# Edge attention of a graph network: the steps of a group's maximum, the matmuls of the next z and the weighted sums in another order

### What does this kernel compute?

```python
h = relu(layernorm(x))                                   # 6250 nodes x 64
msg_in = concat([h[src], h[dst], edge_attr])             # 206250 edges x 160
messages = silu(msg_in @ W1 + b1) @ W2 + b2
att = softmax(silu(msg_in @ Wa1 + ba1) @ Wa2 + ba2, axis=0)
agg = segment_sum(messages * att, dst, num_segments=6250)
out = x + silu(concat([h, agg]) @ Wu1 + bu1) @ Wu2 + bu2
```

### What was edited?

In DVE's order for a group g, `group_max(g-1)` moves from behind the second quarter's addition to behind the third's, with the first logits now ahead of it. `running_max(g-1)` moves behind the fifth addition, followed by `add_part(g-2)`, which stood at the end of the group before, then `one_hots`, `weighted` and the logits of the last three quarters. On PE all `zmm` of the next group come first, then `spread_max(g-1)` and `sums(g-1)`. On ACT `weights(g-1)` moves from behind the third Silu to behind the fifth, between the two halves of the second one-hot. The last group takes an `add_part` more.

```diff
--- before.py
+++ after.py
@@ -515,14 +515,15 @@
                     act.wait_ge(z_ok, g * NQ + q + 1)
                     nc.scalar.activation(silu_rows(a, q), halves(ps_z[q][:]), ACT.Silu).then_inc(silu_ok, 1)
                     if q == 2:
-                        if g > 0 and not is_last(g):
-                            weights(g - 1, 1 - a)
                         if nxt2 is not None:
                             one_hot_abs(nxt2, a, 0)
                     if q == 3 and nxt2 is not None:
                         one_hot_relu(nxt2, a, 0)
                     if q == 4 and nxt2 is not None:
                         one_hot_abs(nxt2, a, 1)
+                    if q == 4 and g > 0 and not is_last(g):
+                        weights(g - 1, 1 - a)
+                    if q == 4 and nxt2 is not None:
                         one_hot_relu(nxt2, a, 1)
             groups(act, group)
             weights(LAST, 0)
@@ -643,16 +644,11 @@
                 quarters = range(tiles(nxt) // TQ) if nxt is not None else []
                 if late:
                     column_max(g - 1)
-                for q in [q for q in (0,) if q in quarters]:
+                for q in quarters:
                     zmm(nxt, 1 - a, q)
                 if late:
                     spread_max(g - 1)
-                for q in [q for q in (1, 2) if q in quarters]:
-                    zmm(nxt, 1 - a, q)
-                if late:
                     sums(g - 1)
-                for q in [q for q in (3, 4) if q in quarters]:
-                    zmm(nxt, 1 - a, q)
             def own_part(b):
 
                 n = (units(b) + 1) // 2 * P
@@ -921,39 +917,36 @@
                 weigh(T, a, a).then_inc(v_ok, 1)
 
             def group(g, a):
-                nxt = following(g)[0]
-                late = not (isinstance(g, int) and g == 0)
-                T = tiles(g)
-                for q in range(T // TQ):
-                    if q + 1 < T // TQ:
-                        add_rows(g, a, q + 1)
-                    if q == 2 and late:
-                        one_hots(g - 1, 1)
-                    if q == 1:
-                        logits(a, 0, 2, silu_ok, g * NQ + 2, s_ok, g * 4)
-                    if q == T // TQ - 1:
-                        logits(a, 2, T // TQ, silu_ok, g * NQ + T // TQ, s_ok, g * 4 + 2)
-                    if q == 0 and late:
-                        group_max(g - 1)
-                    if q == 1 and late:
-                        running_max(g - 1)
-                        one_hots(g - 1, 0)
-                    if q == 2 and late:
-                        weighted(g - 1, 1 - a)
+                nxt = g + 1
+                late = g > 0
+                add_rows(g, a, 1)
+                add_rows(g, a, 2)
+                logits(a, 0, 2, silu_ok, g * NQ + 2, s_ok, g * 4)
+                if late:
+                    group_max(g - 1)
+                add_rows(g, a, 3)
+                add_rows(g, a, 4)
+                if late:
+                    running_max(g - 1)
+                if g > 1:
+                    add_part(g - 2, a)
+                if late:
+                    one_hots(g - 1, 0)
+                    one_hots(g - 1, 1)
+                    weighted(g - 1, 1 - a)
+                logits(a, 2, NQ, silu_ok, g * NQ + NQ, s_ok, g * 4 + 2)
                 dve.wait_ge(s_ok, (g + 1) * 4)
-                nc.vector.tensor_scalar(lgb[:, 0:T], lg[:, 0:T], ba2c[:], None, ALU.add).then_inc(lg_ok, 1)
+                nc.vector.tensor_scalar(lgb[:], lg[:], ba2c[:], None, ALU.add).then_inc(lg_ok, 1)
                 dve.wait_ge(lg_ok, g + 1)
-                nc.vector.tensor_reduce(pmax[:], lgb[:, 0:T], AX.X, ALU.max).then_inc(pmax_ok, 1)
-                if nxt is not None:
-                    add_rows(nxt, 1 - a, 0)
-                if late:
-                    add_part(g - 1, 1 - a)
+                nc.vector.tensor_reduce(pmax[:], lgb[:], AX.X, ALU.max).then_inc(pmax_ok, 1)
+                add_rows(nxt, 1 - a, 0)
 
             def last_group(g, a):
 
                 Q = TL // TQ
                 group_max(g - 1)
                 running_max(g - 1)
+                add_part(g - 2, a)
                 one_hots(g - 1, 0)
                 one_hots(g - 1, 1)
                 weighted(g - 1, 1 - a)
```

### What did one profiled run look like?

The page is one execution under the profiler, slowest core; times in us unless marked ns, Lnnn a source line. Parts: engine busy times, 40 slices in busy tenths (PEclk is TensorE's granted clock), DMA queues, the critical chain, the costliest instruction groups (busy, mean ns, idle before and its releaser), DMA issues.

```text
span 2100.1 us, 20784 instructions
## 1 busy us (share of the span) xinstructions
PE 1159.9 (55%) x7010; PEld 1059.8 (50%) x7010; DVE 988.8 (47%) x1722; ACT 933.2 (44%) x1106; POOL 1530.4 (73%) x1628
## 2 busy tenths in 40 slices
PE   4555445555555555555556555556555555556546
PEld 3555445554555545555545545555445555455544
DVE  6454444444444444444444444444444444444444
ACT  3544444444444444444444444444444444444433
POOL 3777777777777777777777777777777777777770
PEclk9766666667666666667666666666666666666666
DMA  8543444344444444444443343334444433434421
GB/s 235 149 107 105 105 105 105 105 113 117 111 105 105 105 105 105 106 107 115 115 109 105 105 105 105 105 105 111 114 114 107 105 105 105 105 105 105 114 60 38
DMA packets 101987, 228.42 MB, mean 109 GB/s; under 512 B 45184, under 2 KB 65460, under 8 KB 91636
## 3 DMA queue, kind: packets, MB, share of 16 engines
q1 hardware_dynamic: 47588, 120.63, 22.6%
q0 software_dynamic: 51584, 105.75, 18.6%
q10 hardware_dynamic: 2704, 0.66, 0.1%
HBM read 218.91 MB, written 8.00 MB: 108 GB/s over the span
## 4 chain that ended last, share of the span: by engine, by line
POOL 71%; issue 23%; PE 2%; DMA 1%; DVE 1%; ACTq 0%; ACT 0%; POOLq 0%; DVEq 0%; SPq 0%
POOL p_rows L396 71%; DMA p_rows<-p_tab,src_all 1%; PE bank L624 0%; PE bank L718 0%; PE bank L575 0%; PE bank L728 0%; PE bank L660 0%; DMA p_tab<-s 0%; PE bank L568 0%; DVE bank L897 0%; DVE hot L861 0%; ACTq L430 0%; DVE p_rows L780 0%; DMA out<-s 0%; DVE stat L764 0%
## 5 line engine op out<-in xcount | busy, mean ns | idle before, releaser
L396 POOL DMA_INDIRECT p_rows<-p_tab,src_all x1612 | 1522.5, 945 | 521.5 <-issue 489.4
L613 PE MATMUL bank<-q_win,comb 128*128 128x128 f32 x3224 | 621.1, 361 | 456.5 <-ACT s L516 450.4
L613 PEld LDWEIGHTS bank<-q_win,comb 128*128 128x128 f32 x3224 | 553.7, 263 | 496.3 <-issue 425.6
L897 DVE TENSOR_TENSOR bank<-bank,p_rows 128x512 f32<-128x512 f32 x403 | 281.8, 699 | 973.1 <-DMA p_rows<-p_tab,src_all 966.1
L516 ACT ACTIVATE s<-bank 128x512 f32<-128x512 f32 x403 | 240.4, 597 | 1020.2 <-DVE bank L897 1019.2
L624 PE MATMUL bank<-hot,v 128*65 128x96 f32 x3224 | 453.6, 329 | 396.4 <-DVE v L891 396.1
L624 PEld LDWEIGHTS bank<-hot,v 128*65 128x65 f32 x3224 | 438.3, 203 | 417.0 <-DVE v L891 416.6
L484 ACT ACTIVATE comb<-dst_b,row_of 96x1024 f32<-96x1024 int32 (+1 forms) x162 | 217.5, 1343 | 23.6 <-DMA dst_b<-dst_row 23.5
L490 ACT ACTIVATE comb<-comb,ones 96x1024 f32<-96x1024 f32 (+1 forms) x162 | 218.8, 1351 | 2.7
L861 DVE TENSOR_TENSOR hot<-bank,rel 128x960 f32<-128x960 f32 x162 | 184.9, 1142 | 0.0
L884 DVE TENSOR_TENSOR prod<-s,bank 128x512 f32<-128x512 f32 (+2 forms) x163 | 131.8, 808 | 69.9 <-ACT s L516 69.9
(11 more groups left out here) (107 smaller groups left out, 291.1 us busy)
## 6 DMA issues: line engine op xcount, KB each, us to landing
dst_b<-dst_row SPq DMA_DIRECT2D x80, 960.0 KB
p_rows<-p_tab,src_all POOLq DMA_INDIRECT x1612, 2.5
comb<-efT SPq DMA_DIRECT2D x80, 320.0 KB
q_win<-q_tab SPq DMA_DIRECT2D x81, 48.0 KB
p_tab<-s SPq DMA_DIRECT2D x12, 256.0 KB, 2.5
q_tab<-s SPq DMA_DIRECT2D x12, 256.0 KB, 5.8
out<-s SPq DMA_DIRECT2D x6, 256.0 KB, 2.3
x_sb<-x SPq DMA_DIRECT2D x2, 512.0 KB, 4.7
```

The costliest lines, as they stand in the source:

```text
L396: pool.indirect_dma_start(p_rows[:, a, t * H2:(t + 1) * H2], None, p_tab, bass.IndirectOffsetOnAxis(src_all[:, g * TG + t:g * TG + t + 1], ...
L613: last = nc.tensor.matmul(ps_z[q][:, (t % TQ) * H2:(t % TQ + 1) * H2], comb[:, a, t * P:(t + 1) * P], q_win[:, a, :], start=True, stop=True)
L897: nc.vector.tensor_tensor(ps_z[q][:], ps_z[q][:], p_rows[:, a, q * 512:(q + 1) * 512], ALU.add).then_inc(z_ok, 1)
```

### What were the times without the change?

| what | before |
|---|---|
| time, median of 3 runs | 2111.13 us (2110.65 to 2113.65) |
| the profiled execution: its own time, its span | 2101.76 us, 2100.1 us |
| busy: POOL, PE, DVE, ACT | 1530.4, 1159.9, 988.8, 933.2 us |
| PE's granted clock, mean | 0.673 |
| first gather starts, last gather starts | 39.15 us, about 2052 us |
| landing of a gather, 100 to 2000 us: min, median, max | 2.4, 2.5, 8.6 us |
| last full group (79): rows of its last quarter added; its maximum goes through the reduction, through the running maximum | 2039.42; 2045.59, 2046.33 us |
| its logits of three quarters (two instructions); `add_part` of the group before it (three instructions) | 0.95 + 0.95 us; 2045.04 to 2045.66 us |
| last group (80): `add_part` of group 79, rows of its last quarter added | 2055.81, 2057.68 us |
| last group: its own sums begin, the output stage's first rescale | 2065.46, 2073.65 us |

### What was predicted before the run?

POOL's gathers were taken to bound the groups, so steady groups keep their time; the drain's deferred steps put the last group's work about 5.7 us later, giving 2117 us, range 2113.5 to 2120.5.

### Did it help?

New time over old: 1.0025, so close to no change.

| | median, us | ratio to before, 95% interval |
|---|---|---|
| before | 2111.07 (2103.93 to 2114.48) | |
| after | 2116.42 (2109.28 to 2119.67) | 1.0025 (1.0017 to 1.0032) |

These are 37 executions of each. The change costs 5.35 us by the medians, 0.25% with an interval of 0.17 to 0.32%. Single executions of one kernel lie over 10 us apart, so only many of them show it.

The account below looks back on a forecast made before the run.

Parts of the forecast that it names:

- a loop that keeps its time: Steady groups: POOL's gathers set the pace, so the new order was expected neither to gain nor to lose there.
- an end that gets 5.7 us longer: Drain: the last group's part, one-hots, last addition and output stage each come about 5.7 us later.
- POOL bounds the groups, and the steady groups neither gain nor lose: Steady groups: 1612 gathers and their issue time make 2012 us; a first addition delayed to about 11 us costs nothing.
- The sums of group 78 used to begin ahead of the addition of the last rows of group 79: Drain: sums began at 2037.54, ahead of the addition at 2039.42; now they follow it, beginning near 2044.9.
- Group 79's maximum can only be transposed when those sums are done: Drain, PE: transpose waits until 2049.9; group 79's sums begin near 2055.9 instead of 2050.17, what follows about 5.7 us later.
- the work ahead of group 78's sums: Drain: addition 0.7 us, running maximum and part about 0.9, one-hots 2.2, weighting 1.6, before sums near 2044.9.
- the sums themselves: Drain, PE: group 78's sums were put at 5.0 us, ending at 2049.9.
- the one microsecond more that the prediction allowed for a lower one: Drain, PE: sums at the 6.4 us of mid-run clock, instead of 5.0, would add one more microsecond.
- The way to the other side: Drain: last rows land near 2055, DVE takes them while PE sums; at most 2 us remain, 2113 us; within 0.2%: 0.20.

### Why was the prediction right?

The forecast was 2117 us, 5.9 us over before, as the sum of a loop that keeps its time and an end that gets 5.7 us longer; the kernel took 2116.42 us. The main cause of the measured outcome is a longer drain, the stretch from the start of the last gather to the end: 54.0 us where it was 48.4. With only the last three groups in the new order the kernel took 5.46 us more than before; with only the first 78 groups in the new order it took 0.2 us less, which is no difference. The full change cost 5.35 us.

*POOL bounds the groups, and the steady groups neither gain nor lose.* Right. A group is 20 gathers of 1.25 us, 25 us in all. The new order makes the next group's first addition come 11.3 us behind the fifth of its own, and the buffer that it frees is wanted a whole group later. POOL's gaps that ended with an addition stayed at 0.3 us, the normal gap, and the 78 groups in the new order ran at a ratio of 1.0000 (0.9988 to 1.0012).

*The sums of group 78 used to begin ahead of the addition of the last rows of group 79, the last full group, and would now begin about 5.5 us behind it.* Right: 5.1 us behind, where it was 1.9 us ahead. The running maximum, one-hots and weighting had been done under the gathers of group 79, and DVE and PE had waited for rows anyway. Behind the fifth addition they are in the open. The exponentials on ACT (a table load of 1.28 us and two activations behind the fifth Silu) were left out of the sum and nearly set it: they ended at 2045.99 us, 0.3 us before DVE turned to the weighting. By the Trainium skill ("ScalarE: Activation LUTs", What ACT_TABLE_LOAD costs) such a load takes 1283 ns, and a DRAIN instruction of about 1380 ns comes with each switch. The trace agrees on the load, with 1283 ns on average, and shows nothing of the other: the load began at 2044.20 us, 0.02 us after the Silu before it, and the first exponential at 2045.49.

*Group 79's maximum can only be transposed when those sums are done, and everything behind it comes 5.7 us later.* Right in mechanism and nearly in size. The maxima were ready 3.4 us before PE came to them, for it was busy with the sums of group 78. The last rows of the last group were added 11.8 us behind the start of their gather (2067.01 and 2055.26), against 6.0 us before. The first rescale of the output stage came 27.87 us behind the last gather's start, against 21.95, which is 5.9 us more; the output stage itself gave back 0.3 us. Moving the running maximum, the exponentials and the one-hots ahead of the fifth addition in group 79 alone brought the kernel to 2.3 us over before (0.2 to 5.7 by the interval), with a drain of 51.3 us. Moving the weighting too brought it to before, at 0.9996 (0.9984 to 1.0008), with a drain of 50.0 us. PE's new order of matmuls was kept in both; by the second interval it cost at most 1.7 us. The terms erred on both sides: the work ahead of group 78's sums was put 0.4 us too long, and the sums themselves 1.0 us too short, for they were taken from a stretch at a higher clock; the one microsecond more that the prediction allowed for a lower one is what came. Together group 79's sums began 6.25 us later instead of 5.7. They then ran 0.3 us faster than before, which leaves the 5.9 us at the first rescale. That the total came out within 1 us of the forecast is in part luck.

*The way to the other side, a slack in the drain that would take up the delay.* It isn't there. Before, the last gather started at 2051.70 and landed some 2.4 us after that start, near 2054.1 and not near 2055; its rows were added at 2057.68, so they already waited about 3.6 us for DVE. In DVE's order the part of group 79 and the last group's one-hots stand ahead of that addition, and the part needs group 79's sums: DVE stood idle 2.47 us before and 2.42 us after the change until PE had ended them. A delay of those sums therefore passes to the end in both kernels.

What the profile seemed to add is not the change's. The two profiled executions are 9.2 us apart, and 3.6 us of this are a later first gather and a slower pace of the gathers, 1.2510 us against 1.2493. The pace was 1.2494 us with the new order in the first 78 groups and 1.2517 us with the old order in the same groups.

### What carries over to other kernels?

Where one engine sets the pace of a loop, as POOL did here, reordering the others inside it costs nothing that can be measured as long as the slack of an iteration holds; look at the last iteration instead, where the pacing engine stops and all that was deferred stands in a row. A step moved behind the last arriving data is paid once, together with whatever another engine's program order puts behind it. If a loop wants the later order, its last iterations can keep the earlier one: moving the running maximum, the exponentials, the one-hots and the weighting ahead of one addition in one group took the 5 us back, as far as an interval of 2.5 us to either side can tell.

### What did the runs show of the hardware?

The same 40 matmuls of 128x65 by 128x96 took between 4.89 and 6.45 us in the drains of these kernels, by the clock that was granted. Windows over PE, first of before (sums of groups 78 and 79), then of after (78 and 79), then of the kernel with running maximum, one-hots and weighting ahead of group 79's fifth addition (78); columns are the window, its length, busy time and count, the granted clock as a share of 2.4 GHz, DMA share and GB/s.

```profile
2037.50:2042.60 5.10, 4.99 (x40) 0.69 0.20 56
2050.10:2055.70 5.60, 5.53 (x41) 0.63 0.12 35
```
```profile
2047.90:2054.00 6.10, 6.04 (x41) 0.58 0.19 56
2059.80:2065.00 5.20, 5.15 (x41) 0.67 0.00 0
```
```profile
2048.20:2054.80 6.60, 6.53 (x41) 0.53 0.21 57
```

Each mean lies between 0.5 and 1, the two levels of 1.2 and 2.4 GHz: the clock rose inside the sums. In windows of 1 us it is 0.50 up to 2040.5 us and 1.00 from 2041.5 us in the sums that began at 2037.54, and 0.50 up to 2052.9 us in those that began at 2047.96. After an idle stretch of 11.8 us it averaged 0.58 and after one of 5.1 us 0.67, but after one of 7.0 us 0.53. In the kernel with only the last three groups in the new order the sums of group 78 came after 12.3 us of idle time and were the fastest, 4.89 us at 0.70. So the idle time alone does not order them. A term of 5 us in a drain is uncertain by 1.5 us for this alone.

The start and the pace of the gathers also vary from execution to execution. The first gather began between 39.15 and 46.0 us in the six profiles, and the pace lay between 1.2493 and 1.2517 us, which is 3.9 us over 1611 gathers. The output stage, unchanged in all kernels, took 26.1 to 28.7 us; in the longest PE was busy for 23.4 us of it at a mean clock of 0.68, against 21.1 us at 0.76 in before. Single executions of one kernel lay over 10 us apart, and these three can make a large part of that; what sets the start and the pace was not looked into.
